# Graph attention kernel: copies of scores moved out of the gather buffers, a second group gathered early, shift ahead of the first products, last group's values split in two

### What is the reference?

```python
L, C, H, E = (1024, 512, 8, 32768)      # D = C // H = 64
z = _ln(x, ln1_g, ln1_b)
q = (z @ Wq + bq).reshape(L, H, D)
k = (z @ Wk + bk).reshape(L, H, D)
v = (z @ Wv + bv).reshape(L, H, D)
scores = jnp.einsum('ehd,ehd->eh', q[row], k[col]) * scale + bias
m = jax.ops.segment_max(scores, row, num_segments=L)
p = jnp.exp(scores - m[row])
ssum = jax.ops.segment_sum(p, row, num_segments=L)
alpha = p / ssum[row]
out = jax.ops.segment_sum(alpha[:, :, None] * v[col], row, num_segments=L)
x = x + (out.reshape(L, C) @ Wo + bo)
...
```

### What does the change do?

It moves the two halves of `held` from VECw to a part of TR and to PV, and the discarded outputs of the masked maxima from PV to PR and W. GpSimd gathers group 1 right behind group 0, and waits for the last dense scores, no longer for all maxima, before it gathers groups 2 and 3. VectorE folds the last block and makes the shift before it multiplies group 0. ScalarE executes one exponential of a single column ahead of its first one-hot copy. In the last group VectorE scales two of the four tiles of values, ScalarE the other two.

```diff
--- before.py
+++ after.py
@@ -77,6 +77,7 @@
         iota_pi = sb("iota_pi", [P, 1], i32)
         iota_p = sb("iota_p", [P, 1])
         big = sb("big", [P, 1])
+        warm = sb("warm", [P, 1])
         ident = sb("ident", [P, P])
         ones = sb("ones", [P, P])
         b1_col = sb("b1_col", [P, HC])
@@ -129,8 +130,9 @@
         kvst = PR[:, :].rearrange("p (s w) -> p s w", s=2)
         kvst_v = kvst[:, :, C:KVW].rearrange("p s (h e) -> p s h e", e=DV)
         mask = PR[:, 0:N].bitcast(bf16).rearrange("p (s w) -> p s w", s=2)
-        held = VECw[:, 0:4096].bitcast(bf16).rearrange(
-            "p (s k n) -> p s k n", s=2, k=H // 2)
+        held = [rows.bitcast(bf16).rearrange("p (k n) -> p k n", k=H // 2)
+                for rows in (trf[:, N:N + 2048], PV[:, 0:2048])]
+        masked = [PR[:, N:2 * N], W[:, 2:4, :].rearrange("p s c -> p (s c)")]
         odd_max = cmax[:, :, :].rearrange("p b (k two) -> p b k two", two=2)[:, :, :, 1]
         ohd = [PR[:, 0:2048].bitcast(bf16).rearrange("p (j n) -> p j n", j=GT),
                W[:, 0:4, :].rearrange("p s c -> p (s c)").bitcast(bf16).rearrange("p (j n) -> p j n", j=GT)]
@@ -160,6 +162,10 @@
         selT_ps = ps[:, 6, :]
         sums_ps = ps[:, 4:6, 0:HW]
         shift_ps = ps[:, 7, 0:GT * H]
+
+        def dve_tiles(g):
+
+            return DVE_TILES + (g == NG - 1)
 
         def kv_count(g, a):
 
@@ -440,15 +446,16 @@
             pool.sem_inc(pool_go, 1)
             nc.gpsimd.iota(iota_n, pattern=[[-1, P]], base=0, channel_multiplier=0,
                            allow_small_or_imprecise_dtypes=True).then_inc(iota_n_made, 1)
-            gather(0)
+            for g in range(2):
+                gather(g)
             pool.wait_ge(iota_n_made, 1)
             for g in range(SEL_AHEAD):
                 selectors(g)
-            pool.wait_ge(odd_held, NB * H // 2)
-            pool.wait_ge(odd_found, NB)
+            pool.wait_ge(pair_scores, NB * H)
             pool.sem_inc(pool_go, 1)
-            for g in range(1, NGATHER):
+            for g in range(2, NGATHER):
                 gather(g)
+            pool.wait_ge(even_max, NB * H // 2)
             for g in range(NG):
                 if NGATHER <= g + 3 < NG:
                     gather(g + 3)
@@ -582,7 +589,7 @@
                 act.wait_ge(p_made, g + 1)
                 if g >= 2:
                     act.wait_ge(agg_done, g - 1)
-                for j in range(DVE_TILES, GT):
+                for j in range(dve_tiles(g), GT):
                     for h in range(H):
                         last = nc.scalar.activation(pv[g % 2][:, j, h * DV:(h + 1) * DV],
                                                     kvr[g % NGATHER][:, j, C + h * DV:C + (h + 1) * DV],
@@ -607,9 +614,10 @@
                     m = b * H + h
                     act.wait_ge(pair_scores, m + 1)
                     bank = 2 * (m % 4)
-                    nc.scalar.copy(held[:, b % 2, h // 2, :],
+                    nc.scalar.copy(held[b % 2][:, h // 2, :],
                                    ps[:, bank:bank + 2, :].rearrange("p a c -> p (a c)")).then_inc(odd_held, 1)
 
+            nc.scalar.activation(warm[:, :], big[:, :], ACT.Exp, scale=0.0)
             onehots(0)
             onehots(1)
             for g in range(NG):
@@ -901,7 +909,7 @@
                 dve.wait_ge(p_made, g + 1)
                 if g >= 2:
                     dve.wait_ge(agg_done, g - 1)
-                n = DVE_TILES
+                n = dve_tiles(g)
                 vec.tensor_tensor(pv[g % 2][:, 0:n, :].rearrange("p j (h d) -> p j h d", d=DV),
                                   kvr[g % NGATHER][:, 0:n, C:KVW].rearrange("p j (h d) -> p j h d", d=DV),
                                   prob[:, g % 2, 0:n, :].unsqueeze(3).to_broadcast([P, n, H, DV]),
@@ -923,14 +931,14 @@
                     if m >= 4:
                         dve.wait_ge(even_max, m // 2 - 1)
                     bank, at = 2 * (m % 4), m // 2 % 2
-                    vec.tensor_tensor_reduce(out=PV[:, at * N:(at + 1) * N],
+                    vec.tensor_tensor_reduce(out=masked[at],
                                              in0=ps[:, bank:bank + 2, :].rearrange("p a c -> p (a c)"),
                                              in1=mask[:, b % 2, :], scale=1.0, scalar=4 * NEG, op0=ALU.subtract,
                                              op1=ALU.max, accum_out=cmax[:, b, h:h + 1]).then_inc(even_max, 1)
 
             def odd_heads(b):
                 dve.wait_ge(odd_held, (H // 2) * (b + 1))
-                part_max = held[:, b % 2, :, :]
+                part_max = held[b % 2]
                 for n in (512, 256, 128, 64):
                     link(vec.tensor_tensor(part_max[:, :, 0:n], part_max[:, :, 0:n], part_max[:, :, n:2 * n], ALU.max))
                 vec.tensor_reduce(odd_max[:, b, :], part_max[:, :, 0:64], AX.X, ALU.max).then_inc(odd_found, 1)
@@ -942,14 +950,14 @@
                 if b:
                     odd_heads(b - 1)
             dve.wait_ge(even_max, NB * H // 2)
-            for half in range(2):
-                products(0, half)
             odd_heads(NB - 1)
             dve.wait_ge(odd_found, NB)
 
             dve.wait_ge(bmax_out, 1)
             vec.tensor_tensor(shift[:, :, :], cmax[:, :, :], bmax_all[:, :].unsqueeze(1).to_broadcast([P, NB, H]),
                               ALU.add).then_inc(shift_ready, 1)
+            for half in range(2):
+                products(0, half)
 
             for g in range(NG):
                 if g:
@@ -1283,8 +1291,8 @@
                 for j in range(GT):
                     if j == 0:
                         pe.wait_ge(pv_made, g + 1)
-                    if j >= DVE_TILES:
-                        pe.wait_ge(act_pv_made, g * (GT - DVE_TILES) + (j - DVE_TILES + 1))
+                    if j >= dve_tiles(g):
+                        pe.wait_ge(act_pv_made, g * (GT - DVE_TILES) + (j - dve_tiles(g) + 1))
                     for half in range(2):
                         last = mm(sums_ps[:, half, :], sel[g % NSEL][:, j, :], pv[g % 2][:, j, half * HW:(half + 1) * HW],
                                   start=j == 0, stop=j == GT - 1)
```

### What did one profiled run look like?

One profiled execution on the slowest core, in us unless ns is written; L12 is line 12 of the kernel. 1 busy time (PEld: TensorE's weight loads), 2 busy tenths in 40 slices (PEclk: granted clock), 3 DMA queues, 4 the chain that ended last, 5 costly groups with the idle time before them and its releaser, 6 DMA issues.

```text
span 1531.8 us, 20160 instructions
## 1 busy us (share of the span) xinstructions
PE 1299.3 (85%) x4933; PEld 716.6 (47%) x4984; DVE 1056.0 (69%) x1700; ACT 736.8 (48%) x2407; POOL 667.7 (44%) x710
## 2 busy tenths in 40 slices
PE   2699566643776999999999999889999999995997
PEld 1445222211232666666767676644444444442443
DVE  7625799944997899999999999759221154108237
ACT  2204566532664899999999999813100100101010
POOL 2777777776021877777777777200000000010020
PEclk9799899977998999999999999999999999997999
DMA  9612000000011999999999988731101001000001
GB/s 321 216 60 101 9 13 13 7 8 6 7 56 50 361 310 300 304 299 301 303 309 296 307 298 295 242 123 49 55 0 55 0 0 69 0 0 0 0 14 41
DMA packets 81145, 199.18 MB, mean 130 GB/s; under 512 B 24992, under 2 KB 25248, under 8 KB 80800
## 3 DMA queue, kind: packets, MB, share of 16 engines
q0 software_dynamic: 49088, 151.41, 29.9%
q1 hardware_dynamic: 31968, 46.73, 9.2%
HBM read 182.71 MB, written 15.38 MB: 129 GB/s over the span
## 4 chain that ended last, share of the span: by engine, by line
PE 60%; POOL 16%; DVE 11%; issue 9%; DMA 2%; DVEq 1%; ACT 1%; SPq 0%; POOLq 0%
PE ps L1289 16%; POOL records L402 16%; PE ps L1360 11%; PE ps L1269 10%; PE ps L1375 5%; PE ps L1373 5%; PE ps L1333 4%; PE ps L1347 4%; DVE PR L877 3%; PE ps L1322 2%; DMA records<-PV,row_i 1%; DVE VECw L935 1%; PE ps L1127 1%; PE ps L1256 1%; DVE PV L926 1%
## 5 line engine op out<-in xcount | busy, mean ns | idle before, releaser
L402 POOL DMA_INDIRECT records<-PV,row_i x256 | 266.2, 1040 | 106.8 <-issue 105.2
L1269 PE MATMUL ps<-W,ohT 128*128 x806 | 206.1, 387 | 16.5 <-issue 5.0
L1360 PE MATMUL ps<-CT,Xw 128*128 128x512 f32 x384 | 167.0, 597 | 12.9 <-DVE Xw L761 12.9
L463 POOL TENSOR_TENSOR PR<-ACC 128x512 f32<-128x512 f32 x1 | 1.3, 1267 | 368.1 <-DVE ACC L1051 368.1
L882 DVE TENSOR_REDUCE score<-PR 128x32 f32<-128x2048 f32 x71 | 161.4, 2274 | 0.0
L424 POOL DMA_INDIRECT KV<-kv_table,dst_i x140 | 134.6, 961 | 55.7 <-issue 34.5
L547 ACT ACTIVATE TR<-iota_c,recs 128x128 bf16<-128x128 int16 x284 | 90.7, 390 | 79.0 <-DMA recs<-records 62.8
L1216 PE MATMUL ps<-W,oh_b 128*128 128x512 bf16 x280 | 71.2, 400 | 65.8 <-DVE W L845 65.8
L486 ACT ACTIVATE std<-var_e 128x4 f32<-128x4 f32 (+2 forms) x24 | 4.9, 204 | 246.1 <-DVE var_e L755 246.1
L1360 PEld LDWEIGHTS ps<-CT,Xw 128*128 128x128 f32 x384 | 73.5, 192 | 106.1 <-issue 92.3
L1269 PEld LDWEIGHTS ps<-W,ohT 128*128 128x128 bf16 x852 | 78.1, 98 | 95.6 <-DVE PR L877 21.3
(11 more groups left out here) (234 smaller groups left out, 2501.6 us busy)
## 6 DMA issues: line engine op xcount, KB each, us to landing
W<-weights_t SPq DMA_DIRECT2D x6, 1024.0 KB, 6.6
kv_table<-PR SPq DMA_DIRECT2D x8, 516.0 KB, 2.7
Xw<-in_x SPq DMA_DIRECT2D x2, 2048.0 KB, 9.5
records<-PV,row_i POOLq DMA_INDIRECT x256
weights_t<-ACC SPq DMA_DIRECT2D x3, 1024.0 KB, 5.0
weights_t<-KV SPq DMA_DIRECT2D x3, 1024.0 KB, 5.2
KV<-kv_table,dst_i POOLq DMA_INDIRECT x140, 5.8
W<-in_L_gnn_W SPq DMA_DIRECT2D x1, 2048.0 KB, 14.0
```

Source lines behind the costliest of these rows:

```text
L402: nc.gpsimd.indirect_dma_start(out=records[:, :], out_offset=bass.IndirectOffsetOnAxis(ap=row_i[:, t:t + 1], axis=0), in_=rec_src[:, t, :] ...
L1269: last = mm(ps[:, j, :], ohT[:, g % 2, j, :], Qs[:, s, at, :], start=s == 0, stop=s == 2)
L1360: last = mm(bank, X[:, b, m % KC * P:(m % KC + 1) * P], CT[:, b, cols], start=b == 0, stop=b == NB - 1)
```

### How long did it take before?

| what | value |
|---|---|
| time, median of 3 runs | 1531.94 us |
| the profiled execution's own time | 1533.63 us |
| span in its profile | 1531.8 us |
| TensorE busy | 1299.3 us (85%) |
| VectorE busy | 1056.0 us (69%) |
| ScalarE busy | 736.8 us (48%) |
| GpSimd busy | 667.7 us (44%) |
| mean granted TensorE clock | 0.956 of full speed |

### What was expected?

VectorE and TensorE hand groups back and forth, so gains at the loop's ends carry through: 8.6 us at the head, 6.5 left after the first aggregation, less 0.6 at the tail, net 5.9, giving 1526.0 us (1523.0 to 1529.0).

### What happened to the run time?

Run time stayed within half a per cent, down by 0.43%.

The kernel after takes 1526.7 us (median of 7 runs, 1522.88 to 1529.54) against 1533.07 us for the kernel before on the same chip (7 runs, 1531.4 to 1535.25). The ratio is 0.9957, 95% interval 0.9944 to 0.9971, that is 6.6 us of 1533 us, between 4.4 and 8.6 us. The profiled execution took 1526.63 us, its span is 1524.8 us, its mean granted TensorE clock 0.96 of full speed.

What follows compares the result with a forecast made beforehand.

Steps and rivals of the forecast that it cites:

- The waits for rows: Loop head, VectorE before multiplying group 1: waits of 4.26 us and 2.24 us for gathered rows both go.
- the early gather of group 1: Loop head: the change has group 1 in place beforehand, so VectorE's 4.26 and 2.24 us waits for its rows go.
- The order: Loop head: group 0 is late because its products come ahead of 2.73 us of last-block folding; this wait goes too.
- The sum, step by step: Loop head, VectorE rebuilt from 480.2: shift done 483.6, group 1 products and values done 493.0, its reduction 8.6 us earlier.
- The first aggregation: Loop head, TensorE: finishes 1 to 3 us behind the faster VectorE, leaving 6.5 us of the 8.6 us.
- The tail: Loop end: two tiles of values on VectorE take 1.3 to 1.4 us instead of 0.69, costing about 0.6 us.
- The table load: Loop head: the 1.28 us load ahead of the one-hot copies delays the end of group 0's queries by up to 0.8 us.
- The way to the other side: Head: TensorE's low clock and slower maxima, with tail loss, give about 1533 us; chances 0.10 within 0.2%, 0.03 slower.

### Why was the prediction right, and where its account was off?

The forecast was 1526.0 us (1523.0 to 1529.0) from 1531.94 us, a gain of 5.9 us. Measured were 1526.7 us against 1533.07 us, ratio 0.9957 (0.9944 to 0.9971), 6.6 us.

**Main cause.** VectorE stops waiting where the loop over the groups begins, and most of that comes from the order of its instructions: with only the last folding and the shift moved ahead of the first products, everything else as before, the kernel was 4.4 us faster. With everything but this order, that is with the moved copies, the early gathers, the early exponential and the last group's values split in two, it was 1.7 us faster, within the noise. Together they gave 6.6 us. The stretch from the folding of block 6, the last but one, to the reduction of group 2 holds 21.4 to 22.2 us of unbroken work in every variant; what differs is VectorE's idle time in it:

| kernel | VectorE idle, us | stretch, us | ratio to before |
|---|---|---|---|
| before | 9.57 | 31.57 | 1 |
| before, folding and shift ahead of the products | 5.06 | 27.25 | 0.9971 |
| after, products ahead of the folding again | 7.46 | 29.41 | 0.9989 |
| the same, queries of group 1 ahead of the shift matmuls | 4.90 | 26.35 | 0.9973 |
| after, group 1 gathered once the last scores are there | 4.04 | 25.58 | 0.9948 |
| after, last group's values as before | 3.80 | 25.36 | 0.9953 |
| after, without the early exponential | 1.21 | 22.65 | 0.9944 |
| after | 1.21 | 22.75 | 0.9957 |

The idle times and stretches are of one traced execution each, and TensorE's clock alone moves them by 2.6 us (last section); the ratios rest on 4 to 10 timed runs each. So the table shows where the time goes, and does not rank rows that lie closer than that.

**The waits for rows go: right.** The 4.26 and 2.24 us of waiting for group 1's rows are gone in the trace after, and nothing else in the loop changed its pace: the stretch behind it, up to the last two groups, took 476.43 us against 476.34 us.

**What removes them: only half of it named.** The prediction gave the early gather of group 1 as the reason. With group 1 gathered only after the last dense scores the kernel took 1526.75 us, ratio 0.9948 to the kernel before (1534.27 us alongside it), with no wait for a DMA. So what matters is that the gather need not wait for the last maxima, which the moved copies allow; that it runs during the maxima does not matter. And with the folding and the shift moved ahead alone, copies and gathers as before, the kernel was already 4.4 us faster (ratio 0.9971), because the gather is released 5.5 us sooner and the folding fills the time in which VectorE had waited for queries. The forecast gain came out all the same, because its sum follows VectorE in the new order and so holds the order's share without naming it.

**The order: its largest effect was not in the account.** Putting the products back ahead of the folding in the kernel after cost about 5 us (ratio 0.9989, give or take 3 us). One part is that VectorE again waits for group 0's queries with nothing to do, 4.7 us in that trace and 2.0 us in the trace of the same kernel with queries of group 1 moved, where TensorE had the higher clock for group 0's. Another is in TensorE's program, which the prediction did not look at: the queries of group 1 stand behind matmuls that wait for the shift. In that order they started 1.3 us after the shift, at the lower clock, and VectorE lost 0.79 and 1.25 us. With their first half moved ahead of the shift matmuls both waits were gone in the trace; that kernel's ratio, 0.9973, is too close to 0.9989 to show a gain. In the kernel before this was hidden, since those queries were done before the rows came. How much of the 5 us belongs to each part stays open.

**The sum, step by step.** The forecast had the shift done 3.4 us behind the reduction of block 6's folding, and it was. The reduction of group 1 was forecast 16.0 us after the start of the folding of block 6 (493.0 less 477.02); it came 14.9 us after it in the trace of after and 16.1 us after it (493.67 less 477.61) in the trace of the kernel that differs from after only in the last group. The 1.1 us is the wait for the queries of group 0, which TensorE ran in 2.76 us in the one and 4.12 us in the other. The first aggregation was put 1 to 3 us behind; VectorE waited 1.21 us for it in the one and 2.70 us in the other. With the slower of the two traces the stretch is 6.2 us shorter than before, with the faster one 8.8 us; the forecast had 6.5 us.

**The tail: right.** The forecast was a loss of 0.6 us from the second tile on VectorE. Its instruction grew from 0.69 to 1.23 us, and the last flush, counted from the values of the last group but one, came 0.55 us later than in a kernel with one tile there. The forecast left out what TensorE's clock does here: in two of the five traces with two tiles the last aggregation took 5.4 us instead of 3.75 us, three times the cost of the split.

**The table load: right in size, and no gain shows.** It held up the first queries by 0.55 us (0.8 us at most had been forecast). Without it the kernel had a ratio of 0.9944 (0.9924 to 0.9963), not to be told from 0.9957, and the same stretch at the start of the loop, 22.65 us.

**The way to the other side.** TensorE's lower clock did appear in most of the traces, but what it cost was 2.6 us at the start of the loop, and 1.7 us at its end in two traces, too little to turn 6 us of saved waiting around; and the traces do not show slower maxima, whose mark (the start of the folding of block 6) lies at 477.6 to 480.0 us in the kernels with moved copies and at 477.0 and 479.5 us in the two with the old ones.

### What carries over to other kernels?

When a stage hands over to a loop, write down for the first iterations of every engine what it waits for in program order: here VectorE multiplied group 0 while the shift and the gathers hung on a folding that stood behind, and TensorE kept ready queries behind matmuls that needed the shift. A prefetch has only to land before its first use, so first ask which wait guards its buffer, and whether an earlier event would do. Before splitting work between two engines at the end of a loop, check which of them released the last consumer: here it was VectorE, and it got the extra tile. Where TensorE's clock moves a stretch by more than the change does, read from a trace which wait went, and from timed runs what it was worth.

### What did the runs show of the hardware?

The same instructions at the same place got different TensorE clocks from one execution to the next. From 476 to 485, to 494 and to 502 us the trace of after has a granted clock of 1.00 of full speed throughout, and that of the kernel that differs only in the last group has 0.69, 0.88 and 0.92. At the granted clock of 1.00 (2.4 GHz) six 512-column matmuls took 1.47 us, at the lower level (1.2 GHz) 2.74 us. In the second trace the clock was low while the last scores were made (476 to 485 us) and while TensorE, after an idle 1.42 us, ran the queries of group 2 at 492.27. The stretch from the folding of block 6 to the reduction of group 2 is 2.6 us longer with no instruction in it changed: 1.1 us of waits for queries and 1.5 us for the first aggregation. The Trainium skill, in "TensorE: Matmul & The Clock Gate", section "Wait — 56ns, not 53.3ns?", gives 426.7 ns and 215.7 ns from start to start of 512-column matmuls at 1.2 and 2.4 GHz. The traces agree: in the slow queries of the kernel before the weight loads stand 0.43 us apart (480.42, 480.84, 481.27 us), and at the higher clock six matmuls of 0.38 us each took 1.47 us, which leaves 0.218 us from start to start.

A switch to the exponential costs one load of 1.28 us in every trace (478.83 us in after, 488.74 us without the early exponential). The Trainium skill, in "ScalarE: Activation LUTs", section "What ACT_TABLE_LOAD costs", states about 1283 ns for the load, which agrees, and a drain of about 1380 ns with it. No such second term shows here: in the trace without the early exponential the load follows the one-hot copy (488.14 to 488.73 us) within 0.02 us, and in after the early exponential starts at 480.13 us, 0.02 us behind the load.

Of GpSimd's gather instructions behind the last dense scores, the first and the third, which ran beside the folding of the last blocks, took 1.86 and 1.47 us in the trace of after, where the others take 0.94 us; the tiles still landed in time. The Trainium skill, in "DMA: Bandwidth & Descriptors", section "SWDGE vs HWDGE vs iDMA", says that GpSimd writes its descriptors to memory from which a two-port mode of VectorE locks it out. The trace fits that in time, since the instruction of 1.86 us lies wholly within VectorE's 2.75 us of folding at 478.30. But folding alongside is not enough for it: in the kernel with the products ahead of the folding and queries of group 1 moved, the gather instruction at 487.58 us also lay wholly within a folding (2.72 us from 486.54) and took 0.99 us. So the cause stays open.
